# A graph attention layer: the opening is dealt anew between ScalarE, GpSimd, VectorE and SyncE's queue

## The edit

VectorE copied h's chunks 0 and 2 and ScalarE 1 and 3; now VectorE copies chunk 0 and ScalarE the other three, with its third sum of x moved ahead of the copy of chunk 1. GpSimd's product for y's tiles 0 to 3 is gone, and ScalarE scales them one by one between the pieces of r and the masks. The weights travel at the head of SyncE's queue, without the identity, which has a tensor of its own on ScalarE's queue. On TensorE the second piece of s1 stands ahead of the maximum's matmul, and 8 matmuls that nobody reads stand behind the third; the warming is 12 matmuls of 256 columns instead of 7 of 512. On VectorE the first mask is made before the last part of the maximum and the second before step 0; r is first cut at step 2 instead of piece by piece in step 0; steps 1 to 3 are made and taken in two halves. The first masks are 2^88 where adj is set, by a comparison, instead of adj times 1e27, and the cut is 2^88 instead of e^61.

```diff
@@ -46,6 +46,7 @@
 TURNS = UNITS // BODY
 MASK_RING = BODY
 P_RING = PAIR * BODY
+HALVED = 2 * PAIR
 TAIL = (range(0, 3), range(3, 4), range(4, 5), range(5, 6), range(6, 7), range(7, 8))
 GROUPS = len(TAIL)
 LATE = 4
@@ -53,7 +54,8 @@
 LAST_SLOT = P + 2
 LAST_HOME = ((4, 0), (4, 1), (4, 2), (5, 0), (6, 0), (5, 1), (6, 1), (7, 0))
 TINY = float(np.finfo(np.float32).tiny)
-WARMING = 7
+WARM = 2 * P
+WARMING, WARMING_ON, FILLING = 12, 2, 8
 TOTALS_AT = 7
 EXP_AT = 1
 RESIDUAL_AT, MOMENTS_AT, RESULT_AT = 3, 4, 6
@@ -66,7 +68,7 @@
 
 ALPHA = 0.2
 LIFT = 60.0
-CUT = float(np.exp(np.float64(LIFT + 1.0)))
+CUT = 2.0 ** 88
 OPEN = 1.0e27
 EPS = 1e-5
 FIRST = 2 * P
@@ -85,16 +87,16 @@
 
 
         xT = sb("xT", [P, N])
-        weights = sb("weights", [P, 3 * P + 4])
-        wT, a_sb = weights[:, 0:P], weights[:, P:P + 2]
-        w_ext, ident = weights[:, P + 2:2 * P + 4], weights[:, 2 * P + 4:3 * P + 4]
+        weights = sb("weights", [P, 2 * P + 4])
+        wT, a_sb, w_ext = weights[:, 0:P], weights[:, P:P + 2], weights[:, P + 2:2 * P + 4]
+        ident = sb("ident", [P, P])
         ones_sq = sb("ones_sq", [P, P])
         wa1_wide = sb("wa1_wide", [P, P])
         x_copy = sb("x_copy", [P, ROWS])
         x_part = sb("x_part", [P, CHUNKS])
         x_pair = sb("x_pair", [P, 2])
         x_sum = sb("x_sum", [P, 1])
-        warm = sb("warm", [P, BANK], BF16)
+        warm = sb("warm", [P, WARM], BF16)
         table_junk = sb("table_junk", [P, 1])
         x_sum_wide = sb("x_sum_wide", [P, P])
         scores = sb("scores", [P, STEPS, 2])
@@ -167,13 +169,14 @@
 
         wa_ps = ps[:, BANK:BANK + 2]
         max_ps = ps[:, BANK:BANK + P]
-        s1_ps = (ps[:, 3 * BANK:3 * BANK + FIRST], ps[:, 2 * BANK:2 * BANK + FIRST], ps[:, BANK:2 * BANK])
+        s1_ps = (ps[:, 3 * BANK:3 * BANK + FIRST], ps[:, 4 * BANK - FIRST:4 * BANK], ps[:, 2 * BANK:3 * BANK])
         r_turned_ps = ps[0:STEPS, 4 * BANK:4 * BANK + P]
         hsum_ps = ps[:, 5 * BANK:5 * BANK + P]
-        warm_ps = ps[:, 0:BANK]
+        warm_ps = ps[:, 0:WARM]
 
 
         w_landed = sem("w_landed")
+        ident_landed = sem("ident_landed")
         xT_landed = [sem(f"xT_landed{c}") for c in range(len(PIECES))]
         first_adj = [sem("first_adj0"), sem("first_adj1")]
         adj_landed = [sem(f"adj_landed{s}") for s in range(ADJ_RING)]
@@ -258,12 +261,14 @@
 
         @block.sync
         def _(sp):
+            sp.dma_start(weights[:], packed).then_inc(w_landed, 16)
             for i, (lo, hi) in enumerate(PIECES):
                 sp.dma_start(xT[:, lo:hi], x_cols[:, lo:hi]).then_inc(xT_landed[i], 16)
             for k in range(PAIR):
                 sp.dma_start(adj_ring[:, 0, k], adj[0][:, k]).then_inc(first_adj[k], 16)
             for s in range(1, ADJ_RING):
                 sp.dma_start(adj_ring[:, s], adj[s]).then_inc(adj_landed[s], 16)
+            sp.wait_ge(first_mask, PAIR)
             with sp.Fori(1, CHUNKS * TURNS) as turn:
                 for s in range(BODY):
                     sp.wait_ge(mask_ready, turn * BODY + (s - ADJ_RING + 1))
@@ -290,18 +295,6 @@
             pool.wait_ge(xsum_added, 2)
             pool.wait_ge(consts_set, 1)
             nc.gpsimd.tensor_scalar(x_sum_wide[:], ones_sq[:], x_sum[:], None, ALU.mult).then_inc(xsum_spread, 1)
-
-            def make_y(tiles):
-
-                nc.gpsimd.tensor_tensor(y3[:, tiles, 0:P], y3[:, tiles, 0:P],
-                                        f[:, tiles].unsqueeze(2).broadcast_to([P, tiles.stop - tiles.start, P]), ALU.mult
-                                        ).then_inc(y_ready, 1)
-
-            pool.wait_ge(qf_ready, 2)
-            pool.wait_ge(h_copied[0], 1)
-            make_y(slice(0, 2))
-            make_y(slice(2, Y_GROUP))
-
 
             pool.wait_ge(r_rows_ready, 1)
             pool.dma_start(r_dram, r_turned_sb[:]).then_inc(r_stored, 16)
@@ -365,7 +358,7 @@
 
         @block.scalar
         def _(act):
-            act.dma_start(weights[:], packed).then_inc(w_landed, 16)
+            act.dma_start(ident[:], identity).then_inc(ident_landed, 16)
             act.wait_ge(consts_set, 1)
 
             nc.scalar.activation(table_junk[:], eps_col[:], ACT.Exp)
@@ -383,18 +376,19 @@
             def copy_h(c):
                 act.wait_ge(h_summed, c + 1)
                 act.wait_ge(scores_copied, c + 1)
-                nc.scalar.copy(y3[:, c * TILES:(c + 1) * TILES, 0:P], acc(c)[:, :, 0:P]).then_inc(h_copied[1], 1)
+                nc.scalar.copy(y3[:, c * TILES:(c + 1) * TILES, 0:P], acc(c)[:, :, 0:P]).then_inc(h_copied[c % 2], 1)
 
             sum_of_x(0)
             sum_of_x(1)
+            sum_of_x(2)
             copy_h(1)
-            sum_of_x(2)
             sum_of_x(3)
+            copy_h(2)
             copy_h(3)
 
             def first_rows(piece):
 
-                act.wait_ge(s1_summed, piece + 1)
+                act.wait_ge(s1_summed, max(piece + 1, 2))
                 nc.scalar.activation(r[:, R_PIECES[piece]], s1_ps[piece], ACT.Exp, bias=q_bias[:], scale=-(1.0 - ALPHA)
                                      ).then_inc(r_raw, 1)
 
@@ -404,23 +398,28 @@
             nc.scalar.activation(q[:], s2, ACT.Exp, bias=q_bias[:], scale=1.0 - ALPHA).then_inc(qf_ready, 1)
             act.wait_ge(bias_ready, 2)
             nc.scalar.activation(f, s2, ACT.Exp, bias=f_bias[:], scale=ALPHA).then_inc(qf_ready, 1)
+
+            def scale_y(t):
+
+                return nc.scalar.activation(y3[:, t, 0:P], y3[:, t, 0:P], ACT.Copy, scale=y3[:, t, P:P + 1])
+
+            act.wait_ge(qf_ready, 2)
+            act.wait_ge(h_copied[0], 1)
+            scale_y(0).then_inc(y_ready, 1)
             first_rows(1)
             first_rows(2)
+            scale_y(1).then_inc(y_ready, 1)
 
             def mask(s, landed):
                 act.wait_ge(adj_landed[s], landed)
                 nc.scalar.activation(mask_ring[:, s], adj_ring[:, s], ACT.Relu, scale=OPEN).then_inc(mask_ready, 1)
-
-            def scale_y(t, column):
-
-                return nc.scalar.activation(y3[:, t, 0:P], y3[:, t, 0:P], ACT.Copy, scale=column)
 
             def first_y(group):
                 act.wait_ge(qf_ready, 2)
                 act.wait_ge(h_copied[0], group // 4 + 1)
                 act.wait_ge(h_copied[1], 2)
                 for t in range(group * Y_GROUP, (group + 1) * Y_GROUP):
-                    u = scale_y(t, y3[:, t, P:P + 1])
+                    u = scale_y(t)
                 u.then_inc(y_scaled, 1)
 
             def exp_of_h(g, before, tiles):
@@ -432,17 +431,17 @@
 
             for k in range(PAIR):
                 act.wait_ge(adj_landed[1], 16)
-                if k == 1:
-                    act.wait_ge(first_mask, PAIR)
                 m = nc.scalar.activation(mask_ring[:, 1, k], adj_ring[:, 1, k], ACT.Relu, scale=OPEN)
                 if k == 0:
                     m.then_inc(second_mask, 1)
                 else:
                     m.then_inc(mask_ready, 2)
+            scale_y(2)
+            scale_y(3).then_inc(y_ready, 1)
+            mask(2, 16)
             first_y(1)
-            mask(2, 16)
+            mask(3, 16)
             first_y(2)
-            mask(3, 16)
             first_y(3)
             act.wait_ge(scores_copied, CHUNKS)
             nc.scalar.activation(r_cols[:], s1, ACT.Exp, bias=q_bias[:], scale=-(1.0 - ALPHA)).then_inc(r_cols_raw, 1)
@@ -519,18 +518,24 @@
             copy_h(0)
             copy_scores(1)
             copy_scores(2)
-            copy_h(2)
             dve.wait_ge(scores_copied, CHUNKS - 1)
             nc.vector.reduce_max(part_max[:, 0:1], s2[:, 0:STEPS - TILES], AX.X).then_inc(part_max_done, 1)
             dve.wait_ge(part_max_done, 1)
-            nc.vector.tensor_scalar(peak[:], ident, part_max[:, 0:1], None, ALU.mult).then_inc(peak_set, 1)
+            dve.wait_ge(ident_landed, 16)
+            nc.vector.tensor_scalar(peak[:], ident[:], part_max[:, 0:1], None, ALU.mult).then_inc(peak_set, 1)
+            def first_mask_of(k):
+
+                dve.wait_ge(first_adj[k], 16)
+                nc.vector.tensor_scalar(mask_ring[:, 0, k], adj_ring[:, 0, k], 0.0, CUT, ALU.is_gt, ALU.mult).then_inc(first_mask, 1)
+
+            first_mask_of(0)
             dve.wait_ge(h_summed, CHUNKS)
             nc.vector.reduce_max(part_max[:, 1:2], acc(CHUNKS - 1)[:, :, P], AX.X).then_inc(part_max_done, 1)
             dve.wait_ge(peak_set, 1)
             dve.wait_ge(part_max_done, 2)
 
 
-            late_peak = nc.vector.scalar_tensor_tensor(peak[:], ident, part_max[:, 1:2], peak[:], ALU.mult, ALU.max)
+            late_peak = nc.vector.scalar_tensor_tensor(peak[:], ident[:], part_max[:, 1:2], peak[:], ALU.mult, ALU.max)
             late_peak.then_inc(peak_set, 1)
             copy_scores(CHUNKS - 1)
             dve.wait_ge(max_spread, 1)
@@ -539,11 +544,6 @@
             nc.vector.tensor_scalar(q_bias[:], top[:], -(1.0 - ALPHA), LIFT, ALU.mult, ALU.add).then_inc(bias_ready, 1)
```

(69 more changed lines are left out.)

## The program it belongs to

```python
h = x @ W
s1, s2 = h @ a[:128, 0], h @ a[128:, 0]
e = leaky_relu(s1[:, None] + s2[None, :], 0.2)
att = softmax(where(adj > 0, e, -1e12), axis=1)
out = layernorm(x + elu(att @ h))          # eps 1e-5, no weights
```

## Where the time went without the edit

| | before |
|---|---|
| median of 3 runs | 256.66 us (256.12 to 256.85) |
| the profiled execution's own time | 255.65 us |
| span of the profiled execution | 253.5 us |
| TensorE busy (PE) | 244.0 us, 96% |
| VectorE busy (DVE) | 211.0 us, 83% |
| ScalarE busy (ACT) | 146.8 us, 58% |
| GpSimd busy (POOL) | 35.1 us, 14% |
| chain that ended last | PE 88%, DVE 5%, issue 2%, DMA 1%, POOL 1%, ACT 1% |
| granted TensorE clock | 0.999 |

### Profiler output for the unedited kernel

One profiled execution on the slowest core, in us unless ns is written; L12 is line 12 of the kernel. 1 busy time (PEld: TensorE's weight loads), 2 busy tenths in 40 slices (PEclk: granted clock), 3 DMA queues, 4 the chain that ended last, 5 costly groups with the idle time before them and its releaser, 6 DMA issues.

```text
span 253.5 us, 5593 instructions
## 1 busy us (share of the span) xinstructions
PE 244.0 (96%) x2136; PEld 239.4 (94%) x2136; DVE 211.0 (83%) x329; ACT 146.8 (58%) x135; POOL 35.1 (14%) x48
## 2 busy tenths in 40 slices
PE   7968999999999999999999999999999999999991
PEld 3948999999999999999999999999999999999991
DVE  1489888984889998997779997997679997998874
ACT  3769999635683863776630863776630863750252
POOL 0040001200003232000003233000002133000252
PEclk9999999999999999999999999999999999999999
DMA  6995999999999699999991299999992199700011
GB/s 211 393 415 226 424 345 408 400 403 416 429 421 421 240 390 419 326 406 421 384 341 72 61 408 419 309 407 427 371 335 81 49 398 374 255 5 3 1 54 32
DMA packets 12290, 75.44 MB, mean 298 GB/s; under 512 B 1376, under 2 KB 2416, under 8 KB 4080
## 3 DMA queue, kind: packets, MB, share of 16 engines
q1 hardware_dynamic: 10944, 69.74, 70.5%
q0 software_dynamic: 1184, 5.26, 5.1%
q10 hardware_dynamic: 144, 0.20, 0.3%
HBM read 73.07 MB, written 2.11 MB: 297 GB/s over the span
## 4 chain that ended last, share of the span: by engine, by line
PE 88%; DVE 5%; issue 2%; DMA 1%; POOL 1%; ACT 1%; DVEq 0%; POOLq 0%
PE ps L799 84%; PE ps L771 3%; DMA weights<-packed 1%; DVE resid L719 1%; POOL rstd L357 1%; DVE p_ring L563 1%; DVE stats L727 1%; DVE part_sum L713 1%; DVE p_ring L552 1%; ACT exp_h L484 0%; DVE r L557 0%; ACT res L493 0%; DVE moments L731 0%; DVE num L707 0%; DVE mask_ring L545 0%
## 5 line engine op out<-in xcount | busy, mean ns | idle before, releaser
L799 PE MATMUL ps<-y,p_ring 128*128 (+1 forms) x1984 | 223.7, 275 | 2.4 <-POOL y L296 1.0
L799 PEld LDWEIGHTS ps<-y,p_ring 128*128 128x128 f32 x1984 | 222.3, 192 | 3.5 <-POOL y L296 1.4
L552 DVE SCALAR_TENSOR_TENSOR p_ring<-r,q,mask_ring 128x1024 f32<-128x1024 f32 x123 | 156.6, 1319 | 21.0 <-PE ps L799 14.4
L412 ACT ACTIVATE mask_ring<-adj_ring 128x2048 bf16<-128x2048 int32 x62 | 117.0, 1905 | 52.2 <-DVE p_ring L552 41.2
L324 POOL TENSOR_TENSOR h_new<-num,scale 128x1024 f32<-128x1024 f32 x3 | 8.4, 2800 | 108.1 <-issue 76.1
L431 ACT ACTIVATE exp_h<-h_new 128x1024 f32<-128x1024 f32 x3 | 3.2, 1058 | 25.4 <-POOL h_new L324 25.4
L610 DVE TENSOR_SCALAR res<-resid,moments,rstd 128x128 f32<-128x128 f32 x25 | 6.8, 341 | 5.4 <-POOL rstd L337 4.7
L479 ACT ACTIVATE open_h<-ps 128x128 f32<-128x128 f32 (+1 forms) x6 | 1.9, 309 | 13.2 <-DVE floored L697 13.2
L416 ACT ACTIVATE y<-y 128x128 f32<-128x128 f32 x28 | 8.8, 386 | 0.0
L799 PE MATMUL ps<-y,xT 128*128 128x129 f32 x64 | 8.1, 275 | 0.0
L337 POOL TENSOR_TENSOR rstd<-var_eps,power 128x8 f32<-128x8 f32 x3 | 7.6, 2549 | 0.3
(11 more groups left out here) (79 smaller groups left out, 70.5 us busy)
## 6 DMA issues: line engine op xcount, KB each, us to landing
adj_ring<-adj SPq DMA_DIRECT2D x63, 1024.0 KB, 7.5
x_sb<-x_rows POOLq DMA_DIRECT2D x4, 512.0 KB, 11.8
xT<-x_cols SPq DMA_DIRECT2D x3, 512.0 KB, 6.6
r<-r_dram POOLq DMA_DIRECT2D x1, 1536.0 KB, 11.1
out<-res POOLq DMA_DIRECT2D x3, 512.0 KB, 6.5
adj_ring<-adj SPq DMA_DIRECT2D x2, 512.0 KB, 8.5
xT<-x_cols SPq DMA_DIRECT2D x1, 384.0 KB, 4.4
out<-res SPq DMA_DIRECT2D x5, 64.0 KB, 1.6
```

The lines of the kernel that those rows point to most:

```text
L412: nc.scalar.activation(mask_ring[:, s], adj_ring[:, s], ACT.Relu, scale=OPEN).then_inc(mask_ready, 1)
L552: nc.vector.scalar_tensor_tensor(p_tile, rows, q_col, m, ALU.max, ALU.min).then_inc(p_ready, 1)
L799: m = nc.tensor.matmul(sums_of(c, n)[:, 0:YW], p_of(c, k)[:, n * P:(n + 1) * P], y_tile, start=(first and slot == 0), stop=True, skip_grou ...
```

## On the chip

The kernel now needs 0.61% less time.

The changed kernel takes 255.18 us (median of 11 runs, 254.35 to 256.10) against 256.66 us for the kernel before (11 runs, 256.12 to 257.46). The ratio is 0.9939, with a 95% interval from 0.9924 to 0.9954: between 1.2 and 1.95 us faster. (The ratios with intervals in this document are estimated from all runs of both kernels and can differ from the quotient of two medians by up to 0.001.)

What follows compares the result with a forecast made beforehand. The prediction took TensorE to bound the kernel. Removed waits less added delays put step 2 at 20.6 instead of 22.2 us, a gain of 1.6 us carried to the end: 255.1 us, from 254.1 to 256.1.

Steps and rivals of the forecast that it cites:

- TensorE bounds, and the start of step 2 sets the end: TensorE's sums: no stop from 20.42 us on, so step 2 starting at 20.6 instead of 22.2 us gains 1.6 us.
- masks and y keep up at steps 2 and 4: Masks and y ahead of TensorE's later sums: in time by only 0.1 to 0.3 us, so part may be lost.
- ScalarE makes y faster than GpSimd's two products of 1.54 us: Between maximum and step 1: GpSimd's 1.54 us wait goes; ScalarE takes some 0.32 us a tile, four in 1.26 us.
- Step 1 handed over in halves spares half of the wait for a whole step's weights: Before step 1: half the wait for a whole weighed step goes; halves fed at 18.6 and 19.25 us.
- The three cuts of r and the second mask leave VectorE's line: Between the maximum and step 1: these small instructions, 0.61 us on the chain, are removed.
- The copy of h's third chunk, now on ScalarE, delays the maximum's matmul by 0.4 us: Opening: copy waits behind ScalarE's sums of x, ends near 13.0 us; matmul starts about 0.4 us later than 13.49.
- Earlier weights gain 0.1 us, since x's second piece lands at about 5.6 us all the same: Opening loads: weights landing sooner gain little, 0.1 us, because x's second piece still lands at about 5.6 us.
- It ends slower if the shorter warming leaves TensorE at the slow clock in h: h products: warming ending at about 3.75 instead of 4.3 us; about 258.0 us if slow; slower by over 0.3%, chance 0.07.

## Afterwards

### Why the prediction was right in its time, and where its steps were wrong

The prediction was 255.1 us, from 254.1 to 256.1, and the changed kernel takes 255.18 us against 256.66 us.

The main cause is what it named: the stretch behind the maximum of s2. From the start of the maximum's reduction on VectorE to the start of step 2 on TensorE the profile has 8.33 us before and 6.50 us after. From step 2 to the end of the span the two profiles have 231.2 and 231.4 us, so TensorE, which doesn't stop again, hands a gain made ahead of step 2 to the end. With only the parts behind the maximum changed (and the first mask made ahead of the maximum's last part), and loads, warming, h's copies and the order of s1 as before, the kernel took 255.09 us, 0.9936 of the kernel before (0.9913 to 0.9959), where the full change has 0.9939. What the change does in the opening besides is worth nothing measurable on top.

That the median came within 0.1 us of the forecast owes something to luck. From the maximum's matmul on TensorE to the start of step 2 the prediction had 8.7 us before and 6.7 us after; the profiles have 8.82 and 7.00 us. So it counted 2.0 us where 1.82 us were gained, and took 0.4 us off for a delay ahead of that matmul which did not come. The two sums, 1.6 and 1.8 us, both lie in the measured 1.2 to 1.95 us. The times can't tell them apart; the traces can.

Point by point:

- *TensorE bounds, and the start of step 2 sets the end.* Right. Its idle time ahead of the sums fell from 2.4 to 0.6 us. The prediction reckoned that masks and y keep up at steps 2 and 4 by only 0.1 to 0.3 us. At step 2 a little was lost: it takes 1.92 us to step 3's start in the changed kernel, 1.79 us before, since its second half waits for VectorE, which cuts r there.
- *ScalarE makes y faster than GpSimd's two products of 1.54 us.* Wrong as a part of the gain. With y's four tiles made by GpSimd again and everything else changed, the stretch was 6.40 us instead of 6.50 us. TensorE's wait for GpSimd in the profile of before (1.0 us, the largest ahead of the sums) was real, but VectorE was then still busy with cuts and pieces, and TensorE would have had to wait for those. Worse, y on ScalarE stands in front of r's second piece, which the prediction left out: that piece starts 1.78 us behind the reduction, and 1.47 us with y on GpSimd. By its own times the prediction had 0.3 us too little from the maximum's matmul to step 2 (6.7 against 7.00 us).
- *Step 1 handed over in halves spares half of the wait for a whole step's weights.* Right, and about right in size: a whole step's weights take VectorE 1.28 us, and with steps 1 to 3 made and taken whole (and r cut whole) the stretch was 7.06 us, so the halves are worth 0.56 us at step 2 and 0.50 us at step 3.
- *The three cuts of r and the second mask leave VectorE's line.* This is the largest term, by difference and not by a run of its own, and only if the parts add up. At step 3 the full change is 1.70 us ahead of the kernel before (8.42 against 10.12 us behind the reduction); less 0.50 us for the halves and with -0.1 us for y, 1.3 us are left. In the chain of before stood cuts of 0.64 and 0.35 us and the mask of 0.61 us, 1.6 us together; now VectorE makes two pieces of step 0 and both halves of step 1 in one run of 2.65 us, after a wait of 0.55 us for r. That wait is where part of the 1.6 us went.
- *The copy of h's third chunk, now on ScalarE, delays the maximum's matmul by 0.4 us.* It did not. The copy ended at 14.44 us in the changed kernel's profile, and in the execution with y on GpSimd, where h was faster, at 13.09 us, close to the predicted 13.0. But h itself never ended at 12.7 us again, so there was nothing to delay: the last product of h started at 14.47 and 13.13 us, and the maximum's matmul 1.08 us behind it in both, as before (12.41 and 13.49). With the copy left on VectorE and the first mask ahead of the maximum's last part, it was 1.52 us.
- *Earlier weights gain 0.1 us, since x's second piece lands at about 5.6 us all the same.* Not shown, and the premise didn't hold. With the old loads the median was 254.92 us, no difference that the intervals bear. The weights' product started 1.05 us earlier with the new ones (3.59 against 4.64 us), but in the changed kernel's profile TensorE then waited 0.7 us for x's second piece, until 6.21 us.
- *It ends slower if the shorter warming leaves TensorE at the slow clock in h.* The slow clock came about in the profiled execution, but the shorter warming isn't what decides it. The first 18 instructions of h are spaced 0.216 us there instead of 0.112 us, the lower of the two levels (warming matmuls of 256 columns start every 0.213 us there, which is 1.2 GHz), until 9.49 us. With the longer warming and the loads of before, where TensorE was at work from 1.2 us on but for 0.5 us of waiting for the weights, the low level lasted until 9.58 us; the kernel before, with that same warming and those loads, left it at 4.06 us. Two kernels with the changed kernel's own opening left it at 4.41 and 4.78 us, and over all eight profiled executions the rise came at 4.06 to 10.09 us. So it shifts from one execution to the next. The Trainium skill, in "TensorE: Matmul & The Clock Gate", part 1 on the clock gate, says that this point shifts from run to run, by about 0.5 us either way, because the monitor isn't aligned with the kernel's start. The trace agrees that it shifts, but by far more: 5.1 us between three kernels with the same opening.

That last point is also why the two spans (253.5 and 253.9 us) mislead: the profiled execution of before had the rise at 4.06 us and that of after at 9.49 us. Of the 2.06 us by which h's last product started later, 0.55 us are x's second piece (TensorE took it up at 6.21 instead of 5.66 us), and 1.5 us are the products at the slow clock. Over all profiled executions the price of a late rise can be read off roughly. The lead of h's last product between those with the rise at 4.4 to 5.0 us (starts at 13.13 to 13.69) and those at 9.5 to 10.1 us (14.47 to 14.84) is 0.8 to 1.7 us. It isn't more because with a fast clock x's next piece is missing: with six more warming matmuls TensorE stood 0.8 us for it, until 8.34 us. The times go along: the three profiled executions with a late rise took 255.85 to 256.67 us, the four other ones of changed kernels 254.40 to 255.35 us. None came near the 258.0 us that the prediction had for this case. Whether any warming makes the early rise likelier stays open. Both kernels with more of it had narrow times (254.43 to 255.16 and 254.35 to 255.13 us, against 254.35 to 256.10 us), which hints at it, on six runs each.

### What to carry to other kernels

When several things end a wait one after another, the one that ended last in the profile isn't what the wait is worth: ask what the next one's time is, and which engine queue the replacement joins. Here moving a product off GpSimd won nothing, though TensorE had waited 1.0 us for it. Handing VectorE's results over in halves won about 0.5 us, and what is left of the 1.7 us gained by step 3, about 1.3 us, fell to the small instructions that were cleared out of VectorE's line, by difference and not by a run of its own. And compare two single traces by stretches that begin at an event both have, not by their spans: the stretch behind the maximum came out at 6.49 or 6.50 us in five kernels whose spans ran from 253.2 to 254.7 us.

### What was not expected of the hardware

The time at which TensorE reaches its full clock varied between 4.06 and 10.09 us from the start among eight executions with similar openings, and between 4.41 and 9.49 us among three with the same one. A clock column that shows 1.00 from the start doesn't rule a late rise out: the spacing of equal instructions (0.216 against 0.112 us) showed it. The landing of the same load varied too: with the same loads in the same order ScalarE began to sum x's third piece at 7.50 us in one profiled execution and, after a wait for it, only at 8.32 us in another.
